# A transformer layer on eight cores: a pair's softmax division on GpSimd instead of DVE

### What is the reference?

```
xh = layernorm(x)
A1 = einsum(q1, k1)        # rank 4 per head
A2 = einsum(q2, k2)        # rank 8 per head
logits = A1 * A2 * SCALE   # causal: -inf above the diagonal
attn = softmax(logits)
x = x + (attn @ v) @ Wo.T + bo
xh = layernorm(x)
h = silu(xh @ Wg.T) * (xh @ Wu.T)      # hidden width 3072, weights are integers / 127
out = x + h @ Wd.T
```

### Which lines change?

GpSimd runs `invert_sums` and `divide` instead of DVE, in the same slots, ahead of its own conversions, centrings and hidden products of the slot. The inverse is a power of -1 instead of DVE's reciprocal. GpSimd waits on a new semaphore between the two multiplications and after the second. For its constant -1.0 the constant -0.5 moves to another place in SBUF. So that the number of semaphores suffices, the converted weight tiles are signalled in groups of 5 instead of 4. In the tail DVE's division stood after its third section.

```diff
-CGRP = 4
+CGRP = 5
...
@@ gpsimd
+            e.memset(minus_one, -1.0).then_inc(p_const, 1)
...
+            def invert_sums(G):
+                b = G % 2
+                e.wait_ge(ld_dcol[b], 32 * (G // 2 + 1))
+                if G >= 2:
+                    e.wait_ge(st_dinv[b], 16 * (G // 2))
+                e.tensor_tensor(dinv[b], dcol[b], minus_one, ALU.pow).then_inc(den_inv, 1)
+
+            def divide(G):
+                c, p, b = G // 8, G % 8, G % 2
+                to = attn_of(c)[p]
+                e.wait_ge(ld_rinv[b], 32 * (G // 2 + 1))
+                if c == 1:
+                    wait_tile(e, "wo", 0, 7)
+                elif c == 3:
+                    wait_tile(e, "wo", 1, 7)
+                u = un[un_buf(G)]
+                e.tensor_mul(to[0:64, :], u[0:64, 0:512], rinv[b][0:64, :]).then_inc(nrm_low, 1)
+
+                e.wait_ge(nrm_low, G + 1)
+                e.tensor_mul(to[64:128, :], u[64:128, 512:1024], rinv[b][64:128, :]).then_inc(nrm, 1)
+                e.wait_ge(nrm, G + 1)
...
             for n in range(NSLOT):
+                if n in INVERT:
+                    invert_sums(INVERT[n])
+                if n in DIVIDE:
+                    divide(DIVIDE[n])
                 if n in CONV_AT:
...
+            invert_sums(8 * NCH - 1)
+            divide(8 * NCH - 1)
             for (kind, c, m) in TAIL:
@@ vector
-                e.reciprocal(dinv[b], dcol[b]).then_inc(den_inv, 1)
...
-                e.tensor_mul(to[0:64, :], u[0:64, 0:512], rinv[b][0:64, :])
-                e.tensor_mul(to[64:128, :], u[64:128, 512:1024], rinv[b][64:128, :]).then_inc(nrm, 1)
...
-                if n in INVERT:
-                    invert_sums(INVERT[n])
-                if n in DIVIDE:
-                    divide(DIVIDE[n])
...
-            G = 8 * NCH - 1
-            invert_sums(G)
-            for key in TAIL[:3]:
-                section(key)
-            divide(G)
-            for key in TAIL[3:]:
+            for key in TAIL:
                 section(key)
```

More of the change, by code:

```diff
@@ L459, in build @@
     cells = sb("cells_sb", [128, 4], F32, CO + 1568)
-    half = sb("half_sb", [128, 1], F32, CO + 3264)
+    half = sb("half_sb", [128, 1], F32, SM + 768)
+    minus_one = sb("minus_one", [128, 8], F32, CO + 3264)
     mpart = [sb(f"mpart_{i}", [128, 32], F32, CO + 1600 + i * 128) for i in range(2)]
@@ L527, in build @@
     nrm = sem("nrm")
+    nrm_low = sem("nrm_low")
     tile_mm = sem("tile_mm")
@@ L738, in _ @@
             e.memset(half, -0.5).then_inc(p_const, 1)
+            e.memset(minus_one, -1.0).then_inc(p_const, 1)
             for i, name in enumerate(("wqkT", "wq2T", "wk2T")):
                 e.dma_start(out=wqk_sb[i], in_=din[name]).then_inc(ld_wqk[i], 16)
-            e.wait_ge(p_const, 1)
+            e.wait_ge(p_const, 2)
             for T in range(16):
```

### What does the profiler show before the change?

How to read it: one execution, slowest core, us unless ns; L and a number is a source line. 1 busy time by engine, 2 the same in 40 slices (tenths; PEclk the granted TensorE clock), 3 DMA queues, 4 the chain that set the end, 5 groups by cost and what they waited for, 6 DMA issues and landing times.

```text
span 1150.4 us, 20081 instructions; the slowest of 8 cores (1126.0 to 1150.4 us)
## 1 busy us (share of the span) xinstructions
PE 1035.2 (90%) x6112; PEld 421.3 (37%) x6112; DVE 589.4 (51%) x752; ACT 518.3 (45%) x684; POOL 244.3 (21%) x282
## 2 busy tenths in 40 slices
PE   3588776948799898999999999999999999999998
PEld 1243332323233332343333333333333334344443
DVE  4364555437555553567766665568665411452111
ACT  2354443526455454445555555345555562133310
POOL 5340110103233231001222111003121220053320
PEclk9798988979799998999999999999999999999999
DMA  7964659768599996364343533562533445745553
GB/s 197 213 124 59 90 86 167 120 133 134 95 152 162 160 146 140 95 169 128 94 112 102 139 97 85 143 177 51 146 93 98 99 110 132 197 144 153 154 168 116
DMA packets 96089, 148.96 MB, mean 129 GB/s; under 512 B 34154, under 2 KB 38762, under 8 KB 94442
## 3 DMA queue, kind: packets, MB, share of 16 engines
q10 hardware_dynamic: 50080, 88.63, 28.8%
q0 software_dynamic: 3280, 23.86, 16.2%
q1 hardware_dynamic: 42628, 35.19, 13.5%
HBM read 157.52 MB, written 29.49 MB: 163 GB/s over the span
## 4 chain that ended last, share of the span: by engine, by line
PE 68%; DMA 14%; DVE 6%; issue 5%; SPq 3%; ACT 2%; ACTq 1%; POOL 1%; DVEq 0%; POOLq 0%
PE ps L932 40%; PE ps L923 10%; PE ps L907 7%; PE ps L890 4%; DMA rscr<-dinv 4%; DMA rinv<-rscr 3%; DMA xt<-xr 3%; DMA dcol<-un 2%; PE ps L865 2%; DVE mpart L1244 2%; DMA mrow<-mneg 2%; PE ps L813 1%; DVE xn L1313 1%; PE ps L965 1%; PE ps L877 1%
## 5 line engine op out<-in xcount | busy, mean ns | idle before, releaser
L1244 DVE TENSOR_REDUCE mpart<-ps 128x2 f32<-128x1024 f32 (+2 forms) x320 | 340.5, 1064 | 240.1 <-PE ps L890 143.0
L1135 ACT ACTIVATE Pt<-ps 128x1024 bf16<-128x1024 f32 (+1 forms) x320 | 286.4, 895 | 271.0 <-PE ps L907 143.4
L932 PE MATMUL ps<-xn,ring 128*128 128x512 bf16 x1536 | 368.5, 384 | 9.0 <-DVE actg L1334 7.7
L932 PEld LDWEIGHTS ps<-xn,ring 128*128 128x128 bf16 x1536 | 149.3, 99 | 191.8 <-issue 26.7
L762 POOL TENSOR_TENSOR h<-actg,upc 128x512 bf16<-128x512 f32 x96 | 121.4, 1264 | 365.2 <-ACT upc L1175 347.1
L932 PE MATMUL ps<-h,ring 128*128 128x512 bf16 x768 | 177.5, 379 | 0.0
L923 PE MATMUL ps<-Pt,VO 128*128 128x512 bf16 (+3 forms) x640 | 177.2, 359 | 0.0
L890 PE MATMUL ps<-K,Q 33*128 33x512 bf16 (+3 forms) x640 | 114.3, 352 | 30.9 <-DVE mpart L1244 30.6
L1334 DVE SCALAR_TENSOR_TENSOR actg<-th,ps 128x512 f32<-128x512 f32 x96 | 65.8, 685 | 127.9 <-ACT th L1168 125.3
L907 PE MATMUL ps<-Q,K 33*128 33x512 bf16 (+3 forms) x640 | 116.9, 361 | 7.7 <-ACT Pt L1135 5.8
L932 PEld LDWEIGHTS ps<-h,ring 128*128 128x128 bf16 x768 | 74.5, 98 | 87.5 <-issue 1.7
(11 more groups left out here) (69 smaller groups left out, 580.5 us busy)
## 6 DMA issues: line engine op xcount, KB each, us to landing
ring<-wscr ACTq DMA_DIRECT2D x320, 256.0 KB, 3.7
xt<-xr SPq DMA_DIRECT2D x16, 512.0 KB, 9.0
rinv<-rscr SPq DMA_DIRECT2D x64, 128.0 KB, 6.1
out<-resid SPq DMA_DIRECT2D x32, 256.0 KB, 4.2
wscr<-wgT POOLq DMA_DIRECT2D x24, 256.0 KB, 5.9
wscr<-wuT POOLq DMA_DIRECT2D x24, 256.0 KB, 7.5
wscr<-wdT POOLq DMA_DIRECT2D x24, 256.0 KB, 10.0
resid<-xT SPq DMA_DIRECT2D x22, 256.0 KB, 5.5
```

Of the source, the lines that this page charges most:

```text
L932: mm = e.matmul(fb, ring[t % RING][:, k * 128:(k + 1) * 128], rhs[k], start=(first and k == 0), stop=(last and k == 7))
L1135: e.activation(Pt[n % 2].rearrange("p (a t) -> p a t", a=2)[:, :, off:512], S_PS.rearrange("p (a t) -> p a t", a=2)[:, :, off:512], AF.Exp ...
L1244: e.reduce_max(mpart[G % 2].rearrange("p (a x) -> p a x", a=2)[:, :, qt * 4 + rd:qt * 4 + rd + 1], A_PS.rearrange("p (a t) -> p a t", a=2) ...
```

### How long did it take before?

| | before |
|---|---|
| median of 3 runs | 1144.89 us (1138.28 to 1145.89) |
| profiled execution | 1151.92 us, span of its slowest core 1150.4 us |
| spans of the 8 cores | 1126.0 to 1150.4 us |
| TensorE busy (matmuls) | 1035.2 us, 90% |
| DVE busy | 589.4 us, 51% |
| ScalarE busy | 518.3 us, 45% |
| GpSimd busy | 244.3 us, 21% |

### What was predicted before the run?

TensorE was taken to bound the kernel from about 600 us on, 99% busy, with gains only in its earlier idle time. 9 us gained less 2.5 lost, about 6 faster, gave 1139 us, 8 times in 10 between 1129 and 1149.

### Faster or slower?

About level: a run takes 0.4% less time than it did.

The changed kernel took 1139.96 us against 1144.53 us (medians of 20 runs each). The ratio to the kernel before is 0.996, with a 95% interval of 0.9943 to 0.9977, which leaves out 1: 4.6 us faster, under 1%. The profile of the run that put the inversion alone back (x4) fell in a disturbed execution, so only its four undisturbed cores, 0 to 3, are read.

A forecast was written before the change was run, and what follows sets the result against it.

The forecast's parts named there:

- 5 to 6 us at one place: At 442 us DVE stood 5.13 us for broadcast inverses; with that wait on GpSimd, 5 to 6 us come back.
- the other maxima: TensorE's other 26 us of waits for DVE's row maxima in the whole run; 3 to 4 us expected from them.
- the two exposed divisions: TensorE's two waits for a pair's division (14.2 and 2.77 us); each grows by about 1.2 us, 2.5 in all.
- The way to the other side: Hidden products queue behind GpSimd's wait for late inverses, holding up ScalarE and exponentials; a few 3 us stalls give 1150 us.

The follow-up runs named there:

- x4: The changed kernel with all 32 inversions back on DVE, divisions still on GpSimd; ratio to the kernel before 0.9902 (0.9873 to 0.993).

### Why was the prediction right, and where its steps missed?

The forecast was 1139 us from 1145, with a gain of 6 us; measured were 1139.96 from 1144.53, a ratio of 0.996 (0.9943 to 0.9977), a gain of 4.6 us. The total was right, and the direction was too; the stated range of 1129 to 1149 us held both kernels. Of the steps that led to it one held in kind, and the others missed in ways that cancelled, so that the total came out this near is in part luck.

**The main cause.** The change takes two things off DVE, which reduces the row maxima that TensorE's next matmuls wait for: standing for DMA landings, and 50 us of work. Rid of both, the kernel is 0.4% faster; with either put back alone the middle of the measured ratios is back at that of the kernel before. With DVE only standing in its old places, and the work on GpSimd, the kernel took 1.0009 of the time before (0.9979 to 1.0039). With DVE free of the waits but doing 42 us of needless work in the divisions' places it took 1.0006 (0.9963 to 1.0049, which still touches the changed kernel's interval), and with 63 us of it 1.0081 (1.0042 to 1.012). The changed kernel measured beside the last took 0.9955 (0.9917 to 0.9993). The time of one trial doesn't fit well: with the waits and the 42 us of load both put back it was 0.9969 (0.9915 to 1.0022), which tells the changed kernel from the kernel before in neither way. What supports the cause beyond the times is the waits of TensorE: in every profile those for maxima at the late landing are there when DVE stands for the inverses, and those from 470 us on are longer when it has the load. That they make up the 4.6 us is argued, not shown.

- *DVE no longer stands with the maxima behind it, 5 to 6 us at one place.* This held in kind, and was sized somewhat high. The row it went by showed one wait of 4.52 us for a maximum, less than the 5 to 6 us that were counted. Between 400 and 470 us TensorE's waits ended by maxima fell from 3.5 to 0.0 us on the mean core, and all its waits there from 5.9 to 1.2 us. The other profiles split alike: 0.0 us in all four in which DVE doesn't stand there, 2.9 to 6.8 us in the three in which it does. But on another chip the whole of that stretch had 6.8 us of waits with the change too. 5.5 of them were the matmuls that wait for ScalarE to copy the weighed values, which in turn stands for a division. A late landing then still reaches TensorE, by another engine.
- *Another 3 to 4 us from the other maxima.* Mis-sized. All waits for maxima fell from 29.4 to 25.4 us, of which 3.5 us are the place above, so 0.5 us is left for the others. Relief came elsewhere: the waits for DVE's half of the gate (`actg`) fell from 10.3 to 5.9 us, and to 5.3 us in the changed kernel on another chip. Those for its products in the staging of queries and keys (`stg`) fell from 10.3 to 7.0 us, but were 9.7 us on the other chip, so that part is not firm.
- *Relief of DVE is worth nothing from 600 us on.* Too strong. Between 470 and 940 us TensorE's waits are 7.9 to 8.2 us in the four profiles in which DVE is rid of the work, and 10.3 to 13.8 us in the five in which it isn't. That is 2.4 us of the gain from a stretch in which TensorE looked full at 99%: small waits of up to 1.1 us each in both kernels, 11 to 17 to a core.
- *GpSimd's longer work adds 1.2 us at each of the two exposed divisions.* The multiplications were sized right (1.26 us each for 0.69, with 0.14 us between the two). The Trainium skill, in "GPSIMD Engine Reference", section 3.1, gives 1.96 times DVE's time for an fp32 addition of two tensors with 2048 elements in a partition. The trace here has 1260 by 689 ns for a multiplication with 512 elements in a partition, 1.83 times, which is near it. The inversion was left out of the sum, and this is the term that was wrong: a power on 128x8 elements took 1.66 us where the reciprocal took 0.19, 1.47 us more on the same way. Nor did the waits themselves grow as counted: TensorE's two waits for a division were 11.9 us on the mean core before, 5.8 us with the change and 11.2 us with it on another chip, as they end when a DMA has landed, and that moved by more than the multiplications. With both pairs put back on DVE the ratio was 0.9914 (0.9881 to 0.9948), about 5 us below the changed kernel's 0.9955 (measured on another chip) by the middles, where 2 times 2.6 us are 5.2. With all 32 inversions alone put back it was 0.9902 (0.9873 to 0.993). Both intervals overlap with that of the changed kernel, 0.9917 to 0.9993, so the sizes are likely, not certain.
- *The way to the other side: hidden products queue behind GpSimd's waits and hold up ScalarE.* That way itself was small: ScalarE stood 0.4 us for a hidden product on the mean core, against 0.0 before. Something like it came on two other ways. First, ScalarE's copy of the weighed values needs a buffer that an older division frees; it stood 18.2 us for that on the mean core, against 7.2 before. On the slowest core a matmul then waited 7.87 us for the copy that ScalarE had to make next. Second, the centrings of the second norm come behind a division in GpSimd's order. DVE stood for them on all 8 cores, 7.1 us in the mean, where it never had before; on the slowest core TensorE stood 10.21 us behind it. Between 255 and 400 us TensorE's waits rose from 17.2 to 22.6 us. They were 22.6 to 28.3 us in the seven profiles read over all cores with the divisions on GpSimd, and 17.2 and 20.1 us in the two without; but single cores of the changed kernel lie between 13.1 and 32.4 us. Where DVE stands for the inverses as well, no more than 0.5 us comes by way of ScalarE's copy of the up product, and the maxima make up 17.5 and 18.2 us of it instead.
- *The larger conversion group costs nothing.* No run varies it alone. No profile shows a matmul waiting for a weight tile, so nothing speaks against it.

By stage TensorE's waits on the mean core fell by 1.4 us up to 100 us, by 3.0 between 100 and 205, by 2.5 up to 255, by 4.7 at the late landing and by 2.4 between 470 and 940. They grew by 5.4 between 255 and 400 and by 0.4 in the tail. That is 8.4 us less in all, where the time of the slowest core fell by 4.6.

**What stays open.** The price of the way over GpSimd in the time itself. With DVE both standing and working, and GpSimd doing the divisions as well, 1.006 or more was expected if that price were as large as the gain; it was 0.9969 (0.9915 to 1.0022), from four runs. And the inversion moved alone cost nothing measurable, 1.0008 (0.9975 to 1.0041). So the price is seen in the waits of the trace but isn't sized in the time, and the shares of standing and of load in the 4.6 us aren't either.

### What carries over to other kernels?

A wait in an engine's in-order program costs what stands behind it. Before moving work off an engine, list what it must wait for and what comes next in the program of the engine that takes it over: here the maxima came free, and the second norm's centrings and ScalarE's buffer took their place as what was held up. Cost every moved instruction on its new engine by itself, the tiny ones too: with the divisions alone moved and the inversions left on DVE the kernel took 0.9902 of the time before, with both moved 0.996. And a stretch in which the bounding engine is 99% busy can still give a few us, so put needless work of known length back to see what an engine's slack is worth. When an effect is 0.4%, as here, the intervals of two kernels touch easily: look for a wait that comes back with what was put back.

### What did the runs show of the hardware that was not expected?

GpSimd's power of 128x8 elements took 1.63 to 1.69 us in each of 32 executions on the slowest core, longer than its multiplication of 64x512 elements (1.26 us), and 8.6 times DVE's reciprocal of the same tile (0.193 us). A maximum on DVE over 512 bf16 elements from SBUF took 0.676 us, about as long as its f32 multiplication of 64x512 elements (0.689 us). In both kernels single instructions of the second norm took longer than usual where DVE and GpSimd work on it together. In the changed kernel DVE's multiplication took 3.07 us at most, 4.4 times its median, and GpSimd's centring 1.78 us, 1.4 times:

```profile
L1325 DVE TENSOR_TENSOR xn<-cen,rstd x32: 674/692/3072, 271.2 to 1012.5; 128x512 bf16<-128x512 f32 x32
```

```profile
L782 POOL TENSOR_TENSOR cen<-resid,mean x32: 1253/1274/1776, 269.8 to 1009.7; 128x512 f32<-128x512 f32 x32
```

In the kernel before they took 2.73 and 1.78 us at most. That the two engines slow each other here is a guess; no run isolates it.
